# Moving two of four one-hot builds to GpSimd, and one scaling from ScalarE to VectorE

## The chip, the cores and the metric

The kernel runs on one core of a Trainium2 chip. The metric is device time in microseconds (us) of one execution, the median of several. The names of the engines are those of the profile: PE is the tensor engine, DVE the vector engine, ACT the scalar engine, POOL is GpSimd, SP is the sync engine, which here issues DMAs.

## What is computed

The program is a stack of four graph layers over 1250 nodes with 512 features and 40000 edges. All four use the same edge list, `src` and `dst`, and the last two of them also edge weights or edge features. What matters here is that the first and the third layer need sums over edges:

```
beta[dst] summed by src, divided by the number of edges of src      (layer 0)
h[row] * norm[:, None] summed by col, norm from edge_weight          (layer 2)
```

The kernel turns both into products with dense 1250 x 1250 matrices. One of them, `acc_c`, counts the edges between each pair of nodes; the other, `acc_a`, adds up their weights. The stage that builds these two matrices is the one that is changed.

## The kernel before

The program runs in stages, each a block in which every engine has its own instruction list; a stage ends when all engines are through. First `sort_edges` sorts the edges by destination block (128 destinations each, ten blocks) and source third (417 sources each, three thirds), and pads each of the 30 classes to whole groups of 512 edges. Then `edge_matrices` (line 469) builds the two matrices. Then come the layers themselves.

`edge_matrices` runs over 108 groups. A group is four tiles of 128 edges, one edge per partition. For each tile there is a one-hot matrix of the edges' sources, `hot_src` (128 x 417), and one of their destinations, `hot_dst` (128 x 128). A product of the destination one-hot with the source one-hot adds each edge to its place in a 128 x 417 piece of `acc_c`. For `acc_a` the destination one-hot is scaled by the edge's weight. The weight is split into three bf16 parts, so there are three scaled copies (q = 0, 1, 2) beside the plain one.

The work of a group is shared out as follows.

- DVE's `build` (line 487) writes the four plain `hot_dst` (line 492), then for the tiles 0 and 1 the copy scaled by the first part of the weight (line 496) and for all four tiles `hot_src` (line 498). Each of these is one instruction: a comparison of a row of numbers with one number per partition. `hots_built` is raised after each plain `hot_dst` and after the last instruction of the group.
- ACT (line 533) makes the remaining ten scaled copies from the plain `hot_dst`: two for each of tiles 0 and 1, three for each of tiles 2 and 3. It starts a tile when its plain `hot_dst` is there, and a group when PE has finished the group two before it.
- PE (line 552) runs two chunks: four products for `acc_c` (chunk 0), when DVE has built the group; then twelve for `acc_a` (chunk 1), when ACT has scaled all of it. Each chunk raises `chunk_done`.
- DVE's `add` (line 509) adds the two finished chunks from PSUM to `acc_c` and `acc_a` in SBUF.
- POOL sets `acc_a` to zero at the stage's start (line 483), and has nothing else to do in it.

The one-hot tiles and the PSUM banks are held twice (`u` is the group's number modulo 2). The order on DVE is written out: build group g+1, then add group g. So building group g+2 stands behind the addition of group g, and ACT's work on it behind that.

Of the kernel before, what the change touches and what calls it, by code (L numbers as in the profile page):

```python
# [10 lines left out]
ALU = mybir.AluOpType  # L11
# [13 lines left out]
GT = 4  # L25
GE = GT * P
REC = 4
C3 = 417
# [6 lines left out]
NG3 = -(-(E // GE + NK3) // 2) * 2  # L35
# [430 lines left out]
                act.copy(to[:], ps_d[:, 5 + q, 0:NT])  # L466


def edge_matrices(nc, k):

    S = nc.alloc_semaphore
    acc_cleared, hots_built, chunk_done, added = S("acc_cleared"), S("hots_built"), S("chunk_done"), S("chunk_added")
    weighted = S("hots_weighted")
    r = Region(nc, k.acc_end, ARENA_END)
    hot_src = r.take("hot_src", [P, 2, GT, C3 + 1], BF16)
    hot_dst = r.take("hot_dst", [P, 2, GT, 4, P], BF16)
    acc_c, acc_a = (m[:].rearrange("p b n -> p (b n)") for m in (k.acc_c, k.acc_a))
    with nc.Block() as block:  # L480
        @block.gpsimd
        def _(pool):
            pool.memset(acc_a, 0.0).then_inc(acc_cleared, 1)

        @block.vector
        def _(dve):
            def build(g, u):


                for j in range(GT):  # L490
                    t = g * GT + j
                    dve.tensor_scalar(hot_dst[:, u, j, 0, :], k.row128[:], k.slot3_dst[:, bass.ds(t, 1)], None, ALU.is_equal).then_inc(hots_built, 1)  # L492
                for j in range(GT):
                    t = g * GT + j
                    if j < 2:
                        dve.tensor_scalar(hot_dst[:, u, j, 1, :], k.row128[:], k.slot3_dst[:, bass.ds(t, 1)], k.slot_w[:, 0, bass.ds(t, 1)],
                                          ALU.is_equal, ALU.mult)
                    last = dve.tensor_scalar(hot_src[:, u, j, 0:C3], k.node_row[:, 0:C3], k.slot3_src[:, bass.ds(t, 1)], None, ALU.is_equal)
                last.then_inc(hots_built, 1)

            def add(g, u):

                to = dve.value_load(k.place3[0:1, bass.ds(g, 1)], min_val=0, max_val=(NB - 1) * NP + 2 * C3)

                dve.wait_ge(added, g * 2 + 4)
                for c, acc in enumerate((acc_c, acc_a)):
                    dve.wait_ge(chunk_done, g * 2 + c + 5)
                    rows = acc[:, bass.ds(to, C3)]
                    dve.tensor_tensor(rows, k.bank[:, 2 * u + c, 0:C3], rows, ALU.add).then_inc(added, 1)


            dve.memset(acc_c, 0.0).then_inc(added, 4)
            dve.wait_ge(acc_cleared, 1)
            build(0, 0)
            with dve.Fori(0, NG3 // 2 - 1) as i:
                for u in range(2):
                    build(i * 2 + u + 1, 1 - u)
                    add(i * 2 + u, u)
            build(NG3 - 1, 1)
            add(NG3 - 2, 0)  # L520
            add(NG3 - 1, 1)

        @block.scalar
        def _(act):
            with act.Fori(0, NG3 // 2) as i:
                for u in range(2):
                    g = i * 2 + u

                    act.wait_ge(chunk_done, g * 2 + 2)
                    for j in range(GT):  # L530
                        act.wait_ge(hots_built, g * (GT + 1) + j + 1)
                        for q in (1, 2) if j < 2 else (0, 1, 2):
                            last = act.activation(hot_dst[:, u, j, 1 + q, :], hot_dst[:, u, j, 0, :], ACT.Copy,  # L533
                                                  scale=k.slot_w[:, q, bass.ds(g * GT + j, 1)])
                    last.then_inc(weighted, 1)

        @block.tensor
        def _(pe):

            pe.sem_inc(chunk_done, 4)  # L540
            with pe.Fori(0, NG3 // 2) as i:
                for u in range(2):
                    g = i * 2 + u
                    pe.wait_ge(hots_built, g * (GT + 1) + GT + 1)
                    for c, parts in enumerate(((0,), (1, 2, 3))):

                        pe.wait_ge(added, g * 2 + c + 1)
                        if c:
                            pe.wait_ge(weighted, g + 1)
                        for j in range(GT):  # L550
                            for q in parts:
                                m = pe.matmul(k.bank[:, 2 * u + c, 0:C3], hot_dst[:, u, j, q, :], hot_src[:, u, j, 0:C3],  # L552
                                              start=(j == 0 and q == parts[0]), stop=(j == GT - 1 and q == parts[-1]))
                        m.then_inc(chunk_done, 1)
# [1486 lines left out]
def program(nc, a, out):  # L2041
# [44 lines left out]
    used = nc.snapshot_sems()  # L2086
    sort_edges(nc, k, a)
    edge_matrices(nc, k)
    transpose_weights_of_edges(nc, k)
    layer0(nc, k)  # L2090
# [44 lines left out]
```

## Time and profile before

| what | value |
|---|---|
| median of 3 runs | 3513.41 us (3512.76 to 3513.54) |
| the profiled execution | 3509.31 us, of which 3507.4 us are the span shown |
| the stage's one-hots and products in that span | 569.6 to 920.2 us |
| PE, DVE, ACT busy from 570 to 921 us | 329.2, 334.3, 327.0 of 351 us |
| POOL busy from 570 to 921 us | 0 |
| granted clock of PE in that stretch | 0.99 of full speed |

The profile is of one execution. Each instruction has a start and a duration, each idle time of an engine the instruction that ended it. An instruction's recorded duration can reach into the next one's on the same engine, so the cost of one in a row of many is read from start to start. A line number is that of the kernel's text as printed above.

### The profile page before, as it was taken

What the parts mean: (1) busy time and instruction counts of PE and PEld (TensorE: products, weight loads), DVE (VectorE), ACT (ScalarE), POOL (GpSimd) and SP (SyncE); (2) the same over time, 40 slices, a digit from 0 to 9 for tenths busy, and PEclk for the clock granted to TensorE, in tenths of its full rate; (3) what the DMA queues carried; (4) which work ended last, traced back from release to release, by engine and by line L of the source; (5) the groups of instructions that cost most, each with busy time, mean ns of one, the idle gap of its engine ahead of it and who ended that gap; (6) DMA issues with size and microseconds to landing.
All of it is one profiled execution on the core that took longest, in us unless ns stands there. A gap on an engine that the chain in (4) does not pass through costs nothing. (4 is left out here: it accounts for less than half of the span.)

```text
span 3507.4 us, 42047 instructions
## 1 busy us (share of the span) xinstructions
PE 2603.2 (74%) x11071; PEld 1791.6 (51%) x11071; DVE 2235.2 (64%) x4948; ACT 1171.1 (33%) x2612; POOL 1497.7 (43%) x1509
## 2 busy tenths in 40 slices
PE   2600005999898798896697989865889999998767
PEld 1200002444547566564385656533567777766556
DVE  8400006999733577784436778746579999986656
ACT  0000004999703033322121332311225555543441
POOL 0777772000000477774006777722157767641101
PEclk7855557999998899998898999987999999998889
DMA  2000000000204343432033443621158888870101
GB/s 72 2 1 1 1 1 11 0 0 0 75 0 171 102 126 109 129 105 73 25 132 105 131 124 109 105 55 69 45 191 292 271 268 269 266 178 31 39 25 60
DMA packets 126836, 330.84 MB, mean 94 GB/s; under 512 B 29159, under 2 KB 43434, under 8 KB 126702
## 3 DMA queue, kind: packets, MB, share of 16 engines
q0 software_dynamic: 65888, 173.21, 17.4%
q1 hardware_dynamic: 60814, 156.07, 13.9%
q8 instruction: 57, 0.93, 0.1%
q14 instruction: 77, 0.63, 0.1%
HBM read 243.04 MB, written 86.15 MB: 94 GB/s over the span
## 5 line engine op out<-in xcount | busy, mean ns | idle before, releaser
L895 POOL DMA_INDIRECT feature_rows<-in_edge_attr,ids x376 | 416.3, 1107 | 116.0 <-issue 113.6
L1510 POOL DMA_INDIRECT x_got<-table_dram,src_idx x376 | 388.4, 1033 | 159.0 <-issue 89.6
L1058 ACT ACTIVATE pt<-bank 128x512 f32<-128x512 f32 (+1 forms) x480 | 219.9, 526 | 585.0 <-PE bank L1015 584.7
L1024 PE MATMUL bank<-pt,val 128*128 128x417 f32 x960 | 372.9, 524 | 30.8 <-ACT sums L1051 19.7
L180 POOL DMA_INDIRECT slots_dram<-st_rec,st_pos x320 | 312.0, 975 | 123.6 <-issue 89.2
L911 POOL COPY ids<-id_idx 128x188 uint32 x2 | 0.7, 339 | 838.4 <-POOLq L728 838.4
L552 PE MATMUL bank<-hot_src,hot_dst 128*128 128x417 bf16 x1728 | 328.7, 342 | 35.3 <-ACT hot_dst L533 17.1
L533 ACT ACTIVATE hot_dst<-hot_dst,slot_w 128x128 bf16<-128x128 bf16 x1080 | 327.1, 387 | 34.1 <-DVE hot_dst L492 33.0
L1080 DVE CUSTOM_DVE_ANT_0 junk<-bank,mask 128x512 bf16<-128x512 f32 (+1 forms) x480 | 258.1, 597 | 122.1 <-PE bank L997 121.7
L1119 DVE SCALAR_TENSOR_TENSOR pt<-pt,ct 128x1280 f32<-128x1280 f32 x160 | 257.7, 1615 | 72.9 <-ACT pt L1058 72.5
L444 PE MATMUL bank<-ident,slots 128*108 128x128 f32 x12 | 2.8, 423 | 383.6 <-DMA slots<-slots_dram 383.6
L552 PEld LDWEIGHTS bank<-hot_src,hot_dst 128*128 128x128 bf16 x1728 | 156.1, 98 | 208.1 <-ACT hot_dst L533 63.5
L1622 DVE TENSOR_TENSOR msg<-bank,x_got 128x512 f32<-128x512 f32 x376 | 247.9, 680 | 7.8 <-DMA x_got<-table_dram,src_idx 7.8
L1024 PEld LDWEIGHTS bank<-pt,val 128*128 128x128 f32 x960 | 174.5, 194 | 144.7 <-issue 130.7
L398 DVE COPY slot_dst<-slots 128x432 f32<-128x432 f32 x1 | 0.6, 551 | 373.3 <-DMA slots<-slots_dram 373.3
L996 PE MATMUL bank<-keys,queries 128*128 128x512 f32 (+1 forms) x480 | 202.5, 427 | 38.2 <-DMA queries_more<-qk_dram 27.7
L1013 PE MATMUL bank<-queries,keys 128*128 128x512 f32 (+1 forms) x480 | 200.8, 418 | 36.1 <-DVE queries_more L1102 25.2
L1609 DVE SCALAR_TENSOR_TENSOR msg_low<-msg,msg_high 128x512 fp32r<-128x512 f32 x282 | 195.0, 692 | 6.7 <-ACT msg_high L1585 6.5
L444 PEld LDWEIGHTS bank<-ident,slots 128*108 128x108 f32 x12 | 2.4, 211 | 384.4 <-issue 384.4
L1574 ACT CAST edge_turned<-bank 128x512 fp32r<-128x512 f32 x188 | 101.2, 589 | 274.4 <-PE bank L1521 274.4
L1015 PE MATMUL bank<-queries_more,keys_more 67*128 67x512 f32 (+1 forms) x480 | 172.4, 371 | 0.0
L997 PE MATMUL bank<-keys_more,queries_more 67*128 67x512 f32 (+1 forms) x480 | 169.1, 364 | 0.0
(390 smaller groups left out, 6113.6 us busy)
## 6 DMA issues: line engine op xcount, KB each, us to landing
features_dram<-feature_parts POOLq DMA_DIRECT2D x94, 512.0 KB, 3.0
edge_got<-features_dram SPq DMA_DIRECT2D x94, 512.0 KB, 5.1
qk_dram<-qk_high SPq DMA_DIRECT2D x16, 640.0 KB, 3.0
qk_dram<-qk_low SPq DMA_DIRECT2D x16, 640.0 KB, 4.2
keys<-qk_dram SPq DMA_DIRECT2D x32, 320.0 KB, 5.0
queries<-qk_dram SPq DMA_DIRECT2D x32, 320.0 KB, 7.7
at_dram<-at_rows SPq DMA_DIRECT2D x10, 640.0 KB, 5.4
at_raw<-at_dram SPq DMA_DIRECT2D x10, 640.0 KB, 4.0
```

The costliest lines, as they stand in the source:

```text
L180: pool.indirect_dma_start(out=slots_dram, out_offset=bass.IndirectOffsetOnAxis(ap=st_pos[:, u, c:c + 1], axis=0), in_=st_rec[:, u, REC * c ...
L533: last = act.activation(hot_dst[:, u, j, 1 + q, :], hot_dst[:, u, j, 0, :], ACT.Copy, scale=k.slot_w[:, q, bass.ds(g * GT + j, 1)])
L552: m = pe.matmul(k.bank[:, 2 * u + c, 0:C3], hot_dst[:, u, j, q, :], hot_src[:, u, j, 0:C3], start=(j == 0 and q == parts[0]), stop=(j == G ...
L895: pool.indirect_dma_start(out=rows[:, g % FRING, j * ED:(j + 1) * ED], out_offset=None, in_=a.edge_attr_128, in_offset=bass.IndirectOffset ...
L996: pe.matmul(to, queries[:, u, b * P:(b + 1) * P], keys[:, u, at0:at0 + wide], start=True, stop=False)
L1013: pe.matmul(to, keys[:, u, j * P:(j + 1) * P], queries[:, u, at0:at0 + wide], start=True, stop=False)
L1024: m = pe.matmul(k.bank[:, RING + c, 0:C3], at.val[:, j, h // 2, h % 2 * DH:(h % 2 + 2) * DH], pt[:, n % NPT, c * C3:(c + 1) * C3], start=( ...
L1058: act.activation(pt[:, n % NPT, at0:at0 + wide], k.bank[:, bank_of["exp", n // NB, n % NB, c], 0:wide], ACT.Exp).then_inc(exp_done, 1)
L1080: dve.tensor_tensor_reduce(out=junk[:, n % 2, 0:wide], in0=k.bank[:, bank_of["max", h, b, c], 0:wide], in1=k.mask[:, b, at0:at0 + wide], s ...
L1119: dve.scalar_tensor_tensor(pt[:, n % NPT, :], pt[:, n % NPT, :], BOUND, k.ct[:, n % NB, :], ALU.min, ALU.mult).then_inc(p_ready, 1)
L1510: pool.indirect_dma_start(out=xg[:, g % XRING, j, :], out_offset=None, in_=k.table_dram, in_offset=bass.IndirectOffsetOnAxis(ap=k.src_idx[ ...
L1622: dve.tensor_tensor(msg[:, j, :], k.bank[:, 2 + j, :], xg[:, g % XRING, j, :], ALU.add).then_inc(added_x, 1)
```

## The change

POOL builds `hot_src` for the tiles 2 and 3 of every group. Its instructions are written out for all 108 groups, without a loop; for each group it waits until PE has finished the group two before it. DVE builds `hot_src` for the tiles 0 and 1 alone, and makes the first scaled copy for tile 2 as well, which ACT made before; ACT is left with nine copies a group. PE waits for POOL's part ahead of each group's first chunk. POOL's comparison is followed by a multiplication by 1.0 in the same instruction.

```diff
+BY_POOL = (2, 3)
...
-    weighted = S("hots_weighted")
+    weighted, pool_built = S("hots_weighted"), S("pool_hots_built")
...
             pool.memset(acc_a, 0.0).then_inc(acc_cleared, 1)
+            for g in range(NG3):
+                pool.wait_ge(chunk_done, g * 2 + 2)
+                for j in BY_POOL:
+                    t = g * GT + j
+                    last = pool.tensor_scalar(hot_src[:, g % 2, j, 0:C3], k.node_row[:, 0:C3], k.slot3_src[:, t:t + 1], 1.0, ALU.is_equal, ALU.mult)
+                last.then_inc(pool_built, 1)
...
-                    if j < 2:
-                        dve.tensor_scalar(hot_dst[:, u, j, 1, :], k.row128[:], k.slot3_dst[:, bass.ds(t, 1)], k.slot_w[:, 0, bass.ds(t, 1)],
+                    if j < 3:
+                        last = dve.tensor_scalar(hot_dst[:, u, j, 1, :], k.row128[:], k.slot3_dst[:, bass.ds(t, 1)], k.slot_w[:, 0, bass.ds(t, 1)],
                                           ALU.is_equal, ALU.mult)
-                    last = dve.tensor_scalar(hot_src[:, u, j, 0:C3], k.node_row[:, 0:C3], k.slot3_src[:, bass.ds(t, 1)], None, ALU.is_equal)
+                    if j not in BY_POOL:
+                        last = dve.tensor_scalar(hot_src[:, u, j, 0:C3], k.node_row[:, 0:C3], k.slot3_src[:, bass.ds(t, 1)], None, ALU.is_equal)
...
-                        for q in (1, 2) if j < 2 else (0, 1, 2):
+                        for q in (1, 2) if j < 3 else (0, 1, 2):
...
                     pe.wait_ge(hots_built, g * (GT + 1) + GT + 1)
+                    pe.wait_ge(pool_built, g + 1)
```

## Rows read from the trace of the kernel before

**Rows 1.** Waits, 569 to 921 us: who waited for whom, total us, times, longest.

```profile
PEld bank L552 <- ACT hot_dst L533: 63.5, 107, 0.7
ACT hot_dst L533 <- DVE hot_dst L492: 33.0, 54, 13.9
...
DVE acc_a L509 <- PE bank L552: 15.8, 55, 2.6
```

**Rows 2.** Timeline of ACT, PE, DVE, two groups: start, us, instruction, count [idle before].

```profile
641.79 6.08 ACT L533 ACTIVATE hot_dst<-hot_dst,slot_w 128x128 bf16<-128x128 bf16 x20 [0.34 <-DVE hot_dst L492]
648.20 5.50 ACT L533 ACTIVATE hot_dst<-hot_dst,slot_w 128x128 bf16<-128x128 bf16 x18 [0.33 <-DVE hot_dst L492]
...
644.88 6.09 PE L552 MATMUL bank<-hot_src,hot_dst 128*128 128x417 bf16 x32 [0.32 <-ACT hot_dst L533]
...
641.40 0.73 DVE L492 TENSOR_SCALAR hot_dst<-row,slot_dst 128x128 bf16<-128x128 f16 x4
642.05 0.31 DVE L496 TENSOR_SCALAR hot_dst<-row,slot_dst,slot_w 128x128 bf16<-128x128 f16 x1
642.27 0.33 DVE L498 TENSOR_SCALAR hot_src<-node_row,slot_src 128x417 bf16<-128x417 f16 x1
642.51 0.31 DVE L496 TENSOR_SCALAR hot_dst<-row,slot_dst,slot_w 128x128 bf16<-128x128 f16 x1
642.73 0.81 DVE L498 TENSOR_SCALAR hot_src<-node_row,slot_src 128x417 bf16<-128x417 f16 x3
643.44 0.59 DVE L509 TENSOR_TENSOR acc_c<-bank,acc_c 128x417 f32 x1
643.95 0.58 DVE L509 TENSOR_TENSOR acc_a<-bank,acc_a 128x417 f32 x1
644.44 0.74 DVE L492 TENSOR_SCALAR hot_dst<-row,slot_dst 128x128 bf16<-128x128 f16 x4
...
647.30 0.59 DVE L509 TENSOR_TENSOR acc_a<-bank,acc_a 128x417 f32 x1 [0.22 <-PE bank L552]
```

**Rows 3.** POOL's lines: count, ns least/median/most, first and last start, shapes.

```profile
L166 POOL TENSOR_SCALAR pad_rows<-pad_rows x1: 254/254/254, 4.4 to 4.4; 128x1 f32<-128x1 f32 x1
...
L153 POOL IOTA row<- x1: 228/228/228, 3.3 to 3.3; 128x128 f16 x1
...
L151 POOL IOTA node_row<- x1: 1187/1187/1187, 2.2 to 2.2; 128x1280 f16 x1
...
L906 POOL TENSOR_TENSOR feature_parts<-feature_rows,feature_parts x94: 1254/1272/2607, 1190.7 to 2302.5; 128x512 fp32r<-128x512 f32 x94
```

**Rows 4.** Lines of the stage, DVE and ACT, same columns.

```profile
L492 DVE TENSOR_SCALAR hot_dst<-row,slot_dst x432: 132/249/259, 569.6 to 914.2; 128x128 bf16<-128x128 f16 x144
...
L496 DVE TENSOR_SCALAR hot_dst<-row,slot_dst,slot_w x216: 303/310/320, 570.1 to 914.8; 128x128 bf16<-128x128 f16 x108
...
L533 ACT ACTIVATE hot_dst<-hot_dst,slot_w x1080: 384/386/403, 569.9 to 916.8; 128x128 bf16<-128x128 bf16 x180
```

**Rows 5.** POOL beside DVE, later stages: timeline; the last row a line of DVE.

```profile
1207.74 1.26 POOL L906 TENSOR_TENSOR feature_parts<-feature_rows,feature_parts 128x512 fp32r<-128x512 f32 x1 [0.18 <-POOL feature_parts L904]
...
1207.85 1.18 DVE L1095 CAST m<-m_parts 128x10 f32<-128x10 bf16 x1
...
1209.48 0.17 DVE L1095 CAST m<-m_parts 128x10 f32<-128x10 bf16 x1
...
1252.64 2.57 POOL L906 TENSOR_TENSOR feature_parts<-feature_rows,feature_parts 128x512 fp32r<-128x512 f32 x1 [0.19 <-POOL feature_parts L904]
...
1252.60 3.96 DVE L1119 SCALAR_TENSOR_TENSOR pt<-pt,ct 128x1280 f32<-128x1280 f32 x2
...
L117 DVE TENSOR_SCALAR z<-z,norm_mean_var,norm_dev x10: 539/546/1497, 2447.9 to 2478.6; 128x512 f32<-128x512 f32 x10
```

**Rows 6.** POOL and a DVE add of PSUM and SBUF, timeline.

```profile
2567.45 3.23 POOL L1328 TENSOR_TENSOR z<-x,b_edge_row 128x512 f32<-128x512 f32 x2 [11.13 <-DVE x L117]
...
2567.84 0.69 DVE L1447 TENSOR_TENSOR l_part<-bank,h_scaled 128x512 f32<-128x512 f32 x1
```

## The prediction

> **What bounds the kernel now.** The change touches one stage, edge_matrices. I read the waits of that stage first, then two groups on the engines' timeline, then the rows that price the pieces. The waits [rows 1] show no engine that waits for long: PE's weight loads wait for ACT's scaling 107 times, ACT waits for DVE's hot_dst 54 times, and DVE's add waits for PE 55 times. With 108 groups, 54 and 55 mean once in every two groups. That is a ring through three nearly full engines, and the timeline [rows 2] shows its length. ACT begins an even group at 641.79 and scales ten matrices; PE's second chunk starts behind the last of them at 644.88 (3.09 us); DVE's add to acc_a starts at 647.30, when that chunk is done (2.42 us); ACT begins the next even group at 648.20 (0.90 us: the add, then the first hot_dst). The sum is 6.41 us for two groups, 3.205 us a group, and 108 groups make 346 us.
>
> Beside the ring stand the engines' own sums. ACT ran its 20 scalings in 6.08 us: 19 steps of 0.30 us and a last one of 0.39 [rows 4]. DVE's group is read off its start times in the same rows: 0.65 us for four hot_dst, 0.22 for each scaled hot_dst (row weight in the same instruction), 0.24 for each hot_src, 0.51 and 0.49 for the two adds; 0.65 + 2 x 0.22 + 4 x 0.24 + 1.00 is 3.05 us, and from the first hot_dst of one group to that of the next it is 3.04. POOL does nothing in this stage after its memset. So ring, ACT (3.0 to 3.1) and DVE (3.04) lie within 0.2 us of each other, and only a change that relieves all three pays.
>
> **The change part by part.** One scaling leaves ACT: nine instead of ten, 0.30 us less between ACT's start and PE's second chunk. The ring becomes 6.41 - 0.30 = 6.11 us, 3.055 a group, a gain of 0.15 x 108 = 16 us if nothing else grows. It isn't more, since ACT comes only once round the ring.
>
> DVE gains one scaled hot_dst (+0.22) and loses two hot_src (-0.48): 3.04 becomes 2.78 us a group. Taken alone that stays under the ring.
>
> PE gets one more wait ahead of its first chunk, for POOL's two hot_src. Behind it on PE's queue stand all 16 matmuls of the group, and behind those DVE's adds. POOL may start on group g+2 as soon as PE has finished group g, and PE reaches group g+2 only one group, some 3.1 us, later. Two POOL instructions of under 1.5 us each are then ready before PE asks, so this wait costs nothing; cover would end at 1.5 us each.
>
> POOL's instruction, a tensor_scalar on 417 elements from f16 to bf16 with a pointer, stands nowhere in the trace. Its price from the nearest rows [rows 3]: a POOL tensor_scalar on one element took 254 ns, and two iotas that write f16 took 228 ns for 128 and 1187 ns for 1280 elements, 0.83 ns an element. 254 + 416 x 0.83 is 0.60 us, the low end. The tensor_tensor reads two inputs and took 1.27 us (median) for 512 elements; scaled to 417 that is 1.04 us, the high end, and 0.06 more for the pointer. (0.06 is what a second pointer operand costs DVE, 310 against 249 ns [rows 4]; an estimate for POOL.) I take 0.66 us, 0.60 and the pointer, because the operation reads one tensor as the iota writes one.
>
> Where does that time go? POOL is otherwise empty, but DVE feels it. [rows 5] shows a DVE cast of ten elements, 0.17 us when alone, that started 0.11 us behind a POOL tensor_tensor and took 1.18 us. It ended at 1209.03, 0.03 us after POOL's instruction. So it was held to about 0.14 us before POOL's recorded end. The reverse is there too: a POOL tensor_tensor that began 0.04 us behind a long DVE instruction took 2.57 us, twice its 1.27, and the second of the two DVE instructions then waited for it in turn. The two engines exclude each other, and take turns instruction by instruction. Not every DVE instruction is held: the add of a PSUM bank and an SBUF tile at 2567.84 took 0.69 us in the middle of POOL's work [rows 6], which is the kind that acc_c and acc_a get. DVE's one-hots are tensor_scalars, and of those the trace has held ones: the ten that scale z took 546 ns at the median and 1497 at most, the long ones beside POOL's work [rows 5].
>
> So I lay POOL's two instructions against DVE's group. Both POOL's wait and DVE's wait ahead of the acc_a add end when PE finishes a group; call that 0. The first POOL instruction holds DVE's one-hots until 0.66 - 0.14 = 0.52. The add fills 0.51 of that: nothing lost on the first hot_dst (0.01). The second POOL instruction runs from 0.66 to 1.32 and holds until 1.18. The second hot_dst was due at 0.52 + 0.16 = 0.68, so it is 0.50 late. DVE's group is 2.78 + 0.51 = 3.29 us if the add always starts at 0. But then DVE is slower than the ring and falls behind PE; each 0.1 us by which it lags puts more of POOL's time under the adds, and lengthens the ring by as much. With a lag d the group is 3.29 - d on DVE and 3.055 + d/2 on the ring; they meet at d = 0.16 with 3.13. The truth lies between 3.13 and 3.29. I take 3.23, nearer the upper end, since groups don't all lag alike. Against 3.205 that is +0.025 x 108 = +3 us.
>
> **The sum.** The profiled execution took 3509.3 us (span 3507.4 and 1.9 around it); with +3 it would be 3512. The median of the runs, 3513.4, is 4.1 above it, so the forecast on that scale is 3516 us. By the two ends, 3.13 and 3.29, it is -8 to +9 us, 3505 to 3522.
>
> One rule is harsher than these rows. The Trainium skill, "SBUF — State Buffer", section "Who interferes with whom", says that a DVE instruction in a two-port mode and a GpSimd instruction contend for one pair of ports, and that whoever comes first has it for the whole instruction while the other fully blocks. The trace agrees on the blocking, and gives back 0.14 us at the end of each. By the letter of the rule the sum would be the third rival's below, +15 us; by the row it is +3.
>
> **The rivals.** First, faster: DVE's one-hots, at 0.16 to 0.24 us apiece, slip in between POOL's work without loss, or both POOL instructions lie under the adds (1.00 us together). Then only the ring counts: 3.055 a group, 16 us less, 3497 us. For it: POOL's start and the adds hang on the same event. Against it: two holds of 0.52 don't fit under one add of 0.5 unless DVE lags by half a microsecond, which the ring pays for.
>
> Second, slower: POOL's compare and multiply is not as quick as an iota. The place is the second to fourth hot_dst of each group, and it decides from about 0.66 us an instruction on. At 0.95 us the first hold ends at 0.81 and costs 0.30, the second runs from 0.95 to 1.90, holds until 1.76 and costs 0.79 against a hot_dst due at 0.97. DVE's group is 2.78 + 1.09 = 3.87; with the whole of the adds used (a lag of 0.5) 3.37. DVE is the clear bound and lags in every group, so I take 3.5: +0.295 x 108 = +32 us, 3545. At 1.10 us, the high end, the same steps give a loss of 1.39, 0.89 with the lag, 3.67 a group and +50 us, 3563. For it: the trace has no compare of that size on POOL. Against it: both iotas run at one rate.
>
> Third, the hold lasts to POOL's recorded end. The first instruction then costs 0.66 - 0.51 = 0.15; the second, put off by the first hot_dst's turn (0.05, an estimate), runs to 1.37 and costs 0.55 against a hot_dst due at 0.82. DVE's group is 2.78 + 0.70 = 3.48, balanced with the ring 3.20, and 3.34 between them: +15 us, 3528. For it: a hold of that length on an instruction as short as a hot_dst is nowhere measured. Against it: the cast's end.
>
> **How the numbers follow.** Forecast 0.42 (3516, its own range 3505 to 3522), faster rival 0.25, slow POOL 0.23, whole hold 0.10. A change of under 0.2%, 7 us, can't be told from none. Of the forecast's chance 0.07 lie below -7 us, 0.24 within and 0.11 above. Faster: 0.24 of the first rival and 0.07, 0.31. Same: 0.24, and 0.01 each of the first and third rivals, 0.26. Slower: 0.11 + 0.23 + 0.09, 0.43. The range from 3496 to 3560 takes in the faster rival and POOL at up to nearly its high end, and leaves out about a fifth: the ring falling further than 17 us and POOL at or above 1.1 us.
>
> **What would show it.** Right: POOL's two instructions at 0.6 to 0.7 us when not held, starting with the acc_a add; DVE busy nearly without a gap, with one hot_dst of a group recorded as 0.5 us or more longer than the 249 ns; ACT with more idle time than before, waiting for hot_dst; adds at 0.59 us as before; about 3.2 us a group. Wrong: POOL's rows at 0.9 us or more, one-hots that keep 249 ns beside POOL's rows (then the gain comes), or PE waiting for POOL.

## The result, and the profile after

The changed kernel takes 3529.52 us (median of 8 runs, 3523.92 to 3533.21) against 3513.47 of before in the same runs: +16 us, a ratio of 1.0047 with a 95% interval of 1.0036 to 1.0058. It is slower, inside the stated range, and outside the forecast's own (3505 to 3522).

The waits of the stage in the kernel after (who waited for whom, total us, times, longest), beside [rows 1]:

```profile
ACT hot_dst L543 <- DVE hot_dst L501: 83.1, 107, 13.9
PEld bank L563 <- DVE acc_c L519: 82.2, 106, 1.2
PE bank L563 <- POOL hot_src L491: 38.8, 106, 0.8
```

PE now waits for POOL in 106 of 108 groups; that wait was costed at nothing. The row above it puts the wait of PE's weight loads down to DVE's add to acc_c; but by the code a group of PE waits for the adds of the group two before it, and that add is of the group just before. In the timeline below it ends at 644.98, POOL's second one-hot of the group at 645.03, and PE starts at 645.19. ACT waits for DVE in every group instead of every second.

POOL's new line after (count, ns least/median/most, first and last start), beside [rows 3]:

```profile
L491 POOL TENSOR_SCALAR hot_src<-node_row,slot_src x216: 1681/1697/1731, 567.7 to 933.4; 128x417 bf16<-128x417 f16 x108
```

And the timeline after, POOL, PE and one group of DVE (start, us, instruction, count, idle before), beside [rows 2]:

```profile
639.96 15.22 POOL L491 TENSOR_SCALAR hot_src<-node_row,slot_src 128x417 bf16<-128x417 f16 x9
...
641.82 3.01 PE L563 MATMUL bank<-hot_src,hot_dst 128*128 128x417 bf16 x16 [0.36 <-POOL hot_src L491]
645.19 3.01 PE L563 MATMUL bank<-hot_src,hot_dst 128*128 128x417 bf16 x16 [0.36 <-POOL hot_src L491]
...
642.09 0.73 DVE L501 TENSOR_SCALAR hot_dst<-row,slot_dst 128x128 bf16<-128x128 f16 x4
642.73 0.67 DVE L505 TENSOR_SCALAR hot_dst<-row,slot_dst,slot_w 128x128 bf16<-128x128 f16 x1
642.96 0.56 DVE L508 TENSOR_SCALAR hot_src<-node_row,slot_src 128x417 bf16<-128x417 f16 x1
643.43 0.59 DVE L505 TENSOR_SCALAR hot_dst<-row,slot_dst,slot_w 128x128 bf16<-128x128 f16 x1
643.94 0.32 DVE L508 TENSOR_SCALAR hot_src<-node_row,slot_src 128x417 bf16<-128x417 f16 x1
644.18 0.30 DVE L505 TENSOR_SCALAR hot_dst<-row,slot_dst,slot_w 128x128 bf16<-128x128 f16 x1
644.40 0.58 DVE L519 TENSOR_TENSOR acc_c<-bank,acc_c 128x417 f32 x1
644.95 0.59 DVE L519 TENSOR_TENSOR acc_a<-bank,acc_a 128x417 f32 x1
645.46 0.73 DVE L501 TENSOR_SCALAR hot_dst<-row,slot_dst 128x128 bf16<-128x128 f16 x4
```

POOL runs without a gap: nine instructions in 15.22 us, 1.69 each. PE's groups start 3.37 us apart, which is two of them. 3.37 - 3.205 is +0.165 us a group, x 108 = +18 us; the two profiled executions' spans differ by 20. But DVE has no gap either: its group also takes 3.37 us from hot_dst to hot_dst, 2.78 of its own and 0.59 held (the longer rows at 642.73, 642.96 and 643.43). So the trace alone doesn't say which of the two sets the pace, nor whether 1.69 us is POOL's own price or stretched by DVE.

### The profile page after: what moved, and what is told of

It is laid out like the page before. It is cut to its first block and busy times, and to the rows that moved or that the text cites. A ratio compares the mean times of both kernels' runs of the same rounds, so it can differ in the third digit from the quotient of the medians.

```text
span 3527.5 us, 41941 instructions
## 1 busy us (share of the span) xinstructions
PE 2602.4 (74%) x11071; PEld 1799.5 (51%) x11071; DVE 2268.6 (64%) x4840; ACT 1139.5 (32%) x2504; POOL 1860.5 (53%) x1725
## 5 line engine op out<-in xcount | busy, mean ns | idle before, releaser
L491 POOL TENSOR_SCALAR hot_src<-node_row,slot_src 128x417 bf16<-128x417 f16 x216 | 364.3, 1708 | 3.1 <-PE bank L563 3.1
L543 ACT ACTIVATE hot_dst<-hot_dst,slot_w 128x128 bf16<-128x128 bf16 x972 | 295.5, 387 | 83.1 <-DVE hot_dst L501 83.1
```

Of the source, the lines that this page charges most:

```text
L491: last = pool.tensor_scalar(hot_src[:, g % 2, j, 0:C3], k.node_row[:, 0:C3], k.slot3_src[:, t:t + 1], 1.0, ALU.is_equal, ALU.mult)
```

## The experiments

All times are medians, each ratio is to the kernel before in the same runs, with its 95% interval in brackets. Theory one is the slow instruction: POOL's comparison costs 1.68 us by itself, and two a group bind. Theory two is the holds: POOL's instruction is short and stretched, and DVE, held by it, binds.

### The price by itself

```diff
+            pool.tensor_scalar(to[:, 0, 0:C3], n, one, 1.0, ALU.is_equal, ALU.mult)
+            pool.tensor_scalar(to[:, 1, 0:208], k.node_row[:, 0:208], one, 1.0, ALU.is_equal, ALU.mult)
...
+            pool.tensor_scalar(to[:, 5, 0:C3], n, one, 1.0, ALU.add, ALU.mult)
...
+            pool.tensor_copy(to[:, 7, 0:C3], n).then_inc(through, 1)
```

> The kernel before, with nine POOL instructions added on scratch tiles in a stage of their own ahead of the sorting, where DVE does nothing: the one-hot as in the changed kernel (417 elements, f16 to bf16, pointer, is_equal and mult), the same on 208 elements, with an f32 row, with a bf16 row, with f32 row and f32 result, with a constant in place of the pointer, with add in place of is_equal, a tensor_tensor subtract, and a copy. Theory 'slow instruction': POOL's one-hot costs 1.68 us by itself, some 3.4 ns an element, so 208 elements take about 0.97. Rival 'stretched by the holds': alone it takes 0.6 to 0.95 us, 208 elements 0.43 to 0.6, and the 1.69 us in the changed kernel come from waiting for DVE. The variants tell whether the comparison (add would be near 0.6), the 16-bit types (f32 would be near 0.6) or the pointer (the constant would be near 0.6) makes the price.

POOL's timeline in the added stage; DVE does nothing between 0.1 and 18.5 us:

```profile
6.37 1.73 POOL L2054 TENSOR_SCALAR probe_to<-node_row,tile_of 128x417 bf16<-128x417 f16 x1
8.08 0.98 POOL L2055 TENSOR_SCALAR probe_to<-node_row,tile_of 128x208 bf16<-128x208 f16 x1
9.05 1.68 POOL L2056 TENSOR_SCALAR probe_to<-probe_row,tile_of 128x417 bf16<-128x417 f32 x1
10.72 1.68 POOL L2057 TENSOR_SCALAR probe_to<-probe_row,tile_of 128x417 bf16<-128x417 bf16 x1
12.38 1.68 POOL L2058 TENSOR_SCALAR probe_to<-probe_row,tile_of 128x417 f32<-128x417 f32 x1
14.13 1.62 POOL L2059 TENSOR_SCALAR probe_to<-node_row 128x417 bf16<-128x417 f16 x1
15.82 0.62 POOL L2060 TENSOR_SCALAR probe_to<-node_row,tile_of 128x417 bf16<-128x417 f16 x1
16.41 0.98 POOL L2061 TENSOR_TENSOR probe_to<-node_row,probe_row 128x417 bf16<-128x417 f16 x1
17.34 0.53 POOL L2062 CAST probe_to<-node_row 128x417 bf16<-128x417 f16 x1
```

The order of the rows is that of the expectation. With nothing beside it the one-hot takes 1.68 to 1.73 us, half the columns 0.98. It isn't the types (f32 in, bf16 in, f32 out all 1.68) and hardly the pointer (0.06 less without it). It is the comparison: the same instruction with add in place of is_equal takes 0.62. Theory one holds for the price. Why a comparison costs more isn't shown, and no comparison but is_equal was tried.

### POOL's work beside the kernel before

```diff
+            for g in range(NG3):
+                pool.wait_ge(chunk_done, g * 2 + 2)
...
+                    last = pool.tensor_scalar(beside[:, g % 2, j, 0:C3], k.node_row[:, 0:C3], k.slot3_src[:, t:t + 1], 1.0, ALU.is_equal, ALU.mult)
+                last.then_inc(pool_built, 1)
+            pool.wait_ge(pool_built, NG3)
```

> DVE, ACT and PE work exactly as before the change; POOL builds its two one-hots of each group too, into a tile that nobody reads, and nobody waits for POOL but the stage's end. Theory 'slow instruction' (POOL's own 2 x 1.69 us a group bind the changed kernel, and what DVE loses to the holds is only the slack it has): DVE's groups stay near 3.2 us and only the stage's end waits for POOL's last instructions, 108 x 3.38 = 365 us from 567, +8 to +13 us. Rival 'the holds bind' (DVE loses 0.56 us a group to POOL, as in the trace of the changed kernel): DVE's group becomes 3.04 + 0.56 = 3.6 us, +43 us.

3546.56 us, ratio 1.0101 (1.0085 to 1.0116): +34 us, between the two. PE's groups in its timeline, POOL's row, and DVE's longest rows:

```profile
643.16 3.12 PE L565 MATMUL bank<-hot_src,hot_dst 128*128 128x417 bf16 x16 [0.32 <-DVE hot_src L511]
646.60 3.11 PE L565 MATMUL bank<-hot_src,hot_dst 128*128 128x417 bf16 x16 [0.32 <-DVE hot_src L511]
...
639.96 12.00 POOL L494 TENSOR_SCALAR beside<-node_row,slot_src 128x417 bf16<-128x417 f16 x7
...
644.60 0.53 DVE L509 TENSOR_SCALAR hot_dst<-row,slot_dst,slot_w 128x128 bf16<-128x128 f16 x1
644.82 0.42 DVE L511 TENSOR_SCALAR hot_src<-node_row,slot_src 128x417 bf16<-128x417 f16 x1
645.16 0.59 DVE L509 TENSOR_SCALAR hot_dst<-row,slot_dst,slot_w 128x128 bf16<-128x128 f16 x1
```

A group takes 3.44 us, and PE waits for DVE: 3.04 of DVE's own and 0.40 held. Theory one missed here, since DVE has no 0.40 to spare when its own work is 3.04. The holds are a cost of their own: no engine waits for POOL within the stage, so what the group takes beyond 3.205 is theirs. That is 0.235 x 108 = 25 us, and in the profiled executions the stage's last add starts 25.8 us later than before (945.40 against 919.64), 3 us behind POOL's last end. Their spans differ by 36; the other 10 us lie in later stages, whose code is the same, and their cause isn't shown. POOL has no gap here either, and two of its instructions take 3.43 us, a DVE group: the two engines run in step though no semaphore holds DVE to POOL's pace. Why they do isn't shown.

### Only the scaling moves

```diff
-                    if j < 2:
+                    if j < 3:
...
-                        for q in (1, 2) if j < 2 else (0, 1, 2):
+                        for q in (1, 2) if j < 3 else (0, 1, 2):
```

> Only one part of the change: the first scaled copy of tile 2 goes from ACT to DVE; POOL builds nothing, DVE all four source one-hots. DVE's group becomes 3.04 + 0.22 = 3.26 us, over the ring of 3.055, so DVE binds: +0.055 x 108 = +6 us, by both theories. If the ring bound whatever DVE does, it would be -16 us.

3520.89 us, ratio 1.0022 (1.0013 to 1.0032), +8 us. The first one-hots of two groups:

```profile
639.96 0.74 DVE L492 TENSOR_SCALAR hot_dst<-row,slot_dst 128x128 bf16<-128x128 f16 x4
...
643.23 0.74 DVE L492 TENSOR_SCALAR hot_dst<-row,slot_dst 128x128 bf16<-128x128 f16 x4
```

DVE has no gap, and its group takes 3.27 us, the sum's 3.26. The prices of DVE's pieces stand, and relieving ACT alone makes DVE the bound.

### The scaling stays, POOL builds two

```diff
-                    if j < 3:
+                    if j < 2:
```

> The changed kernel without its second part: ACT makes ten scaled copies as before, POOL builds two source one-hots. DVE's own work falls by another 0.22 us to 2.57. Theory 'slow instruction': POOL's 3.37 us a group bind, the time is that of the changed kernel within 3 us. Rival 'DVE with its holds binds': 3.35 - 0.22 = 3.13, then the ring of before, 3.205, binds: 0 us against before.

3529.52 us, ratio 1.0049 (1.0033 to 1.0064): the changed kernel's own time, though DVE has 0.22 us less to do in each group. Its timeline shows where the 0.22 went:

```profile
639.32 11.85 POOL L491 TENSOR_SCALAR hot_src<-node_row,slot_src 128x417 bf16<-128x417 f16 x7
...
641.18 3.01 PE L563 MATMUL bank<-hot_src,hot_dst 128*128 128x417 bf16 x16 [0.36 <-POOL hot_src L491]
644.55 3.01 PE L563 MATMUL bank<-hot_src,hot_dst 128*128 128x417 bf16 x16 [0.36 <-POOL hot_src L491]
...
644.32 0.59 DVE L519 TENSOR_TENSOR acc_a<-bank,acc_a 128x417 f32 x1 [0.20 <-PE bank L563]
```

DVE now idles 0.20 us a group; POOL still has no gap and PE's groups stay 3.37 us apart, as theory one has it. So in the changed kernel POOL sets the pace.

### A POOL instruction as cheap as was forecast

```diff
-                    last = pool.tensor_scalar(hot_src[:, g % 2, j, 0:C3], k.node_row[:, 0:C3], k.slot3_src[:, t:t + 1], 1.0, ALU.is_equal, ALU.mult)
+                    last = pool.tensor_scalar(hot_src[:, g % 2, j, 0:C3], k.node_row[:, 0:C3], k.slot3_src[:, t:t + 1], 0.0, ALU.add, ALU.mult)
```

> The changed kernel with one word of POOL's instruction replaced: add in place of is_equal (and mult by 0.0), which took 0.62 us by itself instead of 1.68. It leaves the comparison out, so tiles 2 and 3 add nothing to the matrices; all other work is as in the changed kernel. This makes the prediction's premise (0.66 us an instruction) true and tests the rest of its sum. Theory 'slow instruction': POOL binds no more and the group is what was forecast, 3.13 to 3.29 us, 3.23 taken: -8 to +9 us against before, 7 to 24 less than the changed kernel. Rival 'the holds bind': DVE still loses 0.56 us a group, 3.35 us, and the time stays near the changed kernel's. If two short instructions hold DVE no more than e1's one long one did (0.1 us), the ring's 3.055 comes through: -16 us.

3509.53 us, ratio 0.9997 (0.9988 to 1.0006): no change from before, as the forecast had it for an instruction of this price.

```profile
642.35 1.22 POOL L491 TENSOR_SCALAR hot_src<-node_row,slot_src 128x417 bf16<-128x417 f16 x2 [2.17 <-PE bank L563]
645.63 1.22 POOL L491 TENSOR_SCALAR hot_src<-node_row,slot_src 128x417 bf16<-128x417 f16 x2 [2.06 <-PE bank L563]
648.58 1.21 POOL L491 TENSOR_SCALAR hot_src<-node_row,slot_src 128x417 bf16<-128x417 f16 x2 [1.73 <-PE bank L563]
651.85 1.22 POOL L491 TENSOR_SCALAR hot_src<-node_row,slot_src 128x417 bf16<-128x417 f16 x2 [2.07 <-PE bank L563]
...
642.38 0.59 DVE L519 TENSOR_TENSOR acc_a<-bank,acc_a 128x417 f32 x1
642.89 1.04 DVE L501 TENSOR_SCALAR hot_dst<-row,slot_dst 128x128 bf16<-128x128 f16 x4
```

POOL starts with DVE's add to acc_a, and the four hot_dst behind it take 1.04 us, not 0.73: 0.31 us held, which gives back most of what the ring gains. It is the second of the four that is held, as the prediction placed it: it takes 0.53 us from 643.08, where 0.24 is usual. Three groups from 642.35 to 651.85 are 3.17 us each; ninety groups from the eleventh on average 3.185 (before 3.206), between the sum's ends of 3.13 and 3.29.

### POOL builds one

```diff
-BY_POOL = (2, 3)
+BY_POOL = (3,)
```

> As the changed kernel, but POOL builds one source one-hot a group (tile 3), DVE three. Theory 'slow instruction': POOL needs 1.69 us of a group and is never waited for; DVE's own work is 2.78 + 0.24 = 3.02 us and it loses half of the 0.56 us at most, so a group takes 3.05 to 3.3 us: -16 to +10 us against before, and 7 to 35 us less than the changed kernel. Rival 'the holds bind', with POOL holding DVE for nearly its whole 1.69 us: of 1.55 us only the adds' 1.0 are covered, 3.02 + 0.55 = 3.57 us, +39 us.

3502.11 us, ratio 0.9971 (0.9960 to 0.9982): 11 us faster than before, 27 faster than the changed kernel, within theory one's range and far from the rival's +39.

```profile
641.61 1.69 POOL L491 TENSOR_SCALAR hot_src<-node_row,slot_src 128x417 bf16<-128x417 f16 x1 [1.42 <-PE bank L563]
644.73 1.69 POOL L491 TENSOR_SCALAR hot_src<-node_row,slot_src 128x417 bf16<-128x417 f16 x1 [1.43 <-PE bank L563]
...
641.69 0.57 DVE L519 TENSOR_TENSOR acc_a<-bank,acc_a 128x417 f32 x1
642.19 0.73 DVE L501 TENSOR_SCALAR hot_dst<-row,slot_dst 128x128 bf16<-128x128 f16 x4
642.83 0.52 DVE L505 TENSOR_SCALAR hot_dst<-row,slot_dst,slot_w 128x128 bf16<-128x128 f16 x1
643.06 0.40 DVE L508 TENSOR_SCALAR hot_src<-node_row,slot_src 128x417 bf16<-128x417 f16 x1
```

POOL waits 1.42 us a group for PE, and a group takes 3.12: DVE's 3.02 and some 0.1 held. The four hot_dst at 642.19 lie wholly inside POOL's 1.69 us and take 0.73 us, as alone. Only the next one, at 642.83, is late: it ends at 643.35, so if it was held first and then took its usual 0.30 us, it began its work at 643.05, 0.25 before POOL's end at 643.30.

### Three in two groups

```diff
-BY_POOL = (2, 3)
+BY_POOL = ((3,), (2, 3))
```

> The changed kernel with POOL building three source one-hots in two groups: tile 3 of every group, tile 2 of the odd ones. POOL needs 3 x 1.69 = 5.07 us for two groups, under the ring's 6.11. DVE's own work is 2.90 us a group on average. Theory 'slow instruction': POOL no longer binds; DVE with 0.1 to 0.3 us of holds a group takes 3.0 to 3.2, the ring 3.055: 3.06 to 3.2 us a group, -16 to -1 us against before, at best 5 us under the kernel with one. Rival 'the holds bind' by which each second instruction in a row costs DVE 0.45 us: 2.90 + 0.1 + 0.23 = 3.23 or more, slower than with one by 10 us.

3527.49 us, ratio 1.0039 (1.0025 to 1.0053): the expected gain missed. The rival had the direction, but its reason isn't what the trace shows, and against the kernel with one the loss is 25 us and not 10.

```profile
642.16 5.06 POOL L491 TENSOR_SCALAR hot_src<-node_row,slot_src 128x417 bf16<-128x417 f16 x3 [1.57 <-PE bank L563]
648.79 5.07 POOL L491 TENSOR_SCALAR hot_src<-node_row,slot_src 128x417 bf16<-128x417 f16 x3 [1.57 <-PE bank L563]
...
645.68 5.86 PE L563 MATMUL bank<-hot_src,hot_dst 128*128 128x417 bf16 x32 [0.79 <-POOL hot_src L491]
652.32 1.42 PE L563 MATMUL bank<-hot_src,hot_dst 128*128 128x417 bf16 x7 [0.78 <-POOL hot_src L491]
```

POOL idles 1.57 us and PE 0.79 us in every two groups: each waits for the other. The odd group's two one-hots end at 642.16 + 2 x 1.69 = 645.54; PE starts on the group at 645.68, and POOL starts on the next odd group at 648.79, when PE is through and the buffer free. That ring, 3.38 + 0.14 + 3.11 = 6.63 us for two groups, has two POOL instructions in a row in it whatever POOL does in the even group.

### POOL scales as well

```diff
-BY_POOL = (2, 3)
+BY_POOL = (3,)
...
+                for j in (2, 3):
+                    pool.wait_ge(hots_built, g * (GT + 1) + j + 1)
+                    last = pool.tensor_scalar(hot_dst[:, g % 2, j, 1, :], hot_dst[:, g % 2, j, 0, :], k.slot_w[:, 0, g * GT + j:g * GT + j + 1], 1.0, ALU.mult, ALU.mult)
+                last.then_inc(pool_scaled, 1)
...
-                    if j < 3:
+                    if j < 2:
...
-                        for q in (1, 2) if j < 3 else (0, 1, 2):
+                        for q in (1, 2):
...
+                            pe.wait_ge(pool_scaled, g + 1)
```

> POOL builds one source one-hot a group (1.69 us) and makes the first scaled copies of tiles 2 and 3 (two multiplications of 128 elements, by the price of the add 0.62 us at 417 some 0.38 us each): 2.5 us a group. ACT makes eight scaled copies, DVE two, three source one-hots: DVE's own 2.80 us, the ring (6.41 - 0.60) / 2 = 2.905, PE's chunks need about 3.0 by their rows with 16 products back to back. Theory 'slow instruction' with POOL under its 3 us: 2.95 to 3.1 us a group, -27 to -11 us against before. Rival 'the holds bind': POOL's three instructions cost DVE 0.3 us or more, 3.1 to 3.2, no better than the kernel with one.

3488.08 us, ratio 0.9927 (0.9914 to 0.9941): 24 us faster than before, the best of all, and within theory one's range.

```profile
642.22 1.70 POOL L492 TENSOR_SCALAR hot_src<-node_row,slot_src 128x417 bf16<-128x417 f16 x1 [0.45 <-PE bank L569]
643.89 0.84 POOL L496 TENSOR_SCALAR hot_dst<-hot_dst,slot_w 128x128 bf16<-128x128 bf16 x2
645.23 1.69 POOL L492 TENSOR_SCALAR hot_src<-node_row,slot_src 128x417 bf16<-128x417 f16 x1 [0.50 <-PE bank L569]
...
639.83 10.92 PE L569 MATMUL bank<-hot_src,hot_dst 128*128 128x417 bf16 x58
```

Two groups, from POOL's start at 642.22 to 648.19, take 5.97 us, 2.99 each. One comparison and two multiplications make 2.5 us of POOL's time, ACT is down to eight copies and DVE to 2.80 us of its own. POOL now waits for PE, and PE and DVE have no gap: 58 products in 10.92 us are 3.01 for a group's sixteen, the time that they take in the changed kernel too. By these rows PE's own work is the next bound.

## Why the prediction was right and wrong

The time and its direction lay within the range and under the likeliest sign, but not by the likeliest case. What happened begins with the second rival, POOL's comparison slower than an iota, at a price beyond that rival's high end. Two of the prediction's own signs of being wrong came: POOL's rows at 0.9 us or more, and PE waiting for POOL. That the time lies in the range is luck, since the range was said to leave out POOL at or above 1.1 us. It is luck too that the third rival's 3528 is the nearest number: its hold to POOL's recorded end isn't what the runs show, and it took POOL at 0.66 us.

- **The ring and the engines' sums** held. The scaling moved alone gave +8 us, 3.27 a group, where the same prices say +6 and 3.26.
- **POOL's price is the step that failed.** "I take 0.66 us, 0.60 and the pointer, because the operation reads one tensor as the iota writes one": it takes 1.68. The pointer's 0.06 was right, and 0.62 is what the instruction takes with add. The reading that one input means 0.83 ns an element doesn't carry over to a comparison, which measured 3.3 to 3.6 ns an element: (1.68 - 0.98) / 209, or with the first row's 1.73. The one tensor_scalar on POOL before was a comparison too (L166, is_ge), but of a single element, so its 254 ns could not show a slope.
- **"This wait costs nothing; cover would end at 1.5 us each"** named the right point, and the price passed it: 2 x 1.69 us is more than any group had, and PE waits for POOL in 106 groups.
- **The holds** are real, and at the forecast's own price the sum for them was right: some 3.18 us a group measured with the 0.62 us instruction, 3.13 to 3.29 forecast and 3.23 taken. The hold itself was smaller than the 0.51 us of the upper end: 0.31 in the group shown. Carried to a long instruction the sum would be far too high: it takes the hold to last nearly the whole instruction, and the trace with one comparison shows four hot_dst pass through the middle of it.
- **By the rule of the Trainium skill**, "SBUF — State Buffer", section "Who interferes with whom", whoever comes first has the port pair for the whole instruction. That agrees with the tensor_tensor of [rows 5] but for its last 0.14 us, and not with the comparison: in the kernel with one, four hot_dst started 0.58 us into its 1.69 and took their usual 0.73. Beside the two instructions with add the same four took 1.04, so they can be held. Here the measurement decides.
- **The slow rival's time** (3545, up to 3563) was too high although its price was too low: two errors that partly cancel. It charged DVE with a hold for most of each instruction, where the bound is POOL's own 3.37 us.

## What to carry to other kernels

Before work goes to an idle engine, price that operation there, by itself and at its size: the kind of operation (is_equal or add) made a factor of 2.7 on POOL, more than types, pointer or a second input. An engine that takes over work with two buffers must fit it not only into the group, but into the ring of buffer free, build, consume. And what to move is decided by the prices: one comparison and two multiplications fit POOL where two comparisons don't.

## What the runs showed of the hardware that was not expected

- POOL's tensor_scalar with is_equal and mult on 128x417: 1.68 us with each of the types tried; with add and mult 0.62; a tensor_tensor subtract 0.98; a copy with a cast 0.53.
- The comparison holds DVE's one-hots not throughout, but near its end (until 0.25 us before it, in the kernel with one) and, where a second follows at once, again early in that one: the scaled hot_dst at 643.43 after, 0.09 us behind the start of a POOL instruction, took 0.59 instead of 0.30. What POOL does in between was not tried.
- Two comparisons a group cost DVE 0.40 us when its own work was 3.04 us, and 0.59 when it was 2.78. Own work and holds add up to two POOL instructions in a row both times (3.44 and 3.37 us). In the second case DVE has that time to lose, since PE waits for POOL; in the first nobody does, and what sets the 0.40 isn't shown.
